# A decoder block on eight cores: all engine orders laid out anew, and one more projection chunk split

### Which function is being tuned?

```python
# 1. gated mixing: cumulative sums in place of attention, then a gated feed-forward
qkv = rms(x) @ w_qkv.T
w = exp(rms(k)); y = sigmoid(rms(q)) * cumsum(w * v) / (cumsum(w) + 1e-6)
u, g = split(y @ w_swiglu.T); x = x + u * silu(g) @ w_out.T
# 2. attention over itself (q, k, v) and over a context (qx, kx, vx), 16 heads, 8 key heads;
#    the inputs of q, k, v, qx are rounded to fp8, q and k are normalised by head
core = softmax(ln(q) @ ln(k).T / sqrt(128)) @ v
xout = softmax(ln(qx) @ ln(kx).T / sqrt(128)) @ vx
x = ln(x + fp8(concat(core, xout) / smooth) @ wproj.T * scales)     # added to the residual
# 3. two of eight low-rank experts on a shared feed-forward
out = mix @ W2 + combine.sum() * b2 + l2                              # normalised again
```

### What was edited?

All orders are replaced: of the weight chunks, of every engine's steps, of the banks. Beyond order, the following moves from engine to engine or changes in number:

| step | before | after |
| --- | --- | --- |
| dummy turns of TensorE | 32 | 24 |
| split chunks of the output projection | 2, 3 | 2, 3, 4 |
| low parts on VectorE / GpSimd | 21 / 7 | 26 / 4 |
| normalisation of heads on VectorE / ScalarE | 6 / 18 | 3 / 21 |
| their shifts, on VectorE | 18 | 21 |
| copies of the turned probabilities on VectorE / ScalarE | 4 / 12 | 0 / 16 |
| sums before the rounding of the attention output, VectorE / GpSimd | 7 / 9 | 6 / 10 |

```diff
-CHUNKS = [("qkv", 0), ("qkv", 1), ("ug", 0), ("ug", 1), ("out", 0), ("k", 0), ("ug", 2), ("vx", 0), ("q", 0), ("k", 1), ("out", 1),
-    ("kx", 0), ("v", 0), ("q", 1), ("ug", 3), ("q", 2), ("v", 1), ("q", 3), ("proj", 0), ("q", 6), ("q", 4), ("kx", 1), ("q", 7),
...
+CHUNKS = [("qkv", 0), ("qkv", 1), ("ug", 0), ("ug", 1), ("out", 0), ("k", 0), ("vx", 0), ("q", 0), ("k", 1), ("kx", 0), ("ug", 2), ("v",
+    0), ("out", 1), ("q", 1), ("ug", 3), ("q", 2), ("v", 1), ("q", 3), ("proj", 0), ("q", 6), ("q", 4), ("kx", 1), ("proj", 4), ("q",
...
-CAT_SUMS = {"dve": [4, 8, 9, 10, 11, 13, 14], "pool": [0, 1, 2, 3, 5, 6, 7, 12, 15]}
+CAT_SUMS = {"dve": [5, 6, 7, 10, 13, 14], "pool": [0, 1, 2, 3, 4, 8, 9, 11, 12, 15]}
...
+        def wait_shifted(eng, item):
+            for by, items in SHIFTED.items():
+                if item in items:
+                    eng.wait_ge(shifted_head[by], items.index(item) + 1)
...
                 load_weights(sp, 1)
+                sp.dma_start(ctx_in[:], a["ctx"]).then_inc(ctx_loaded, 16)
                 load_weights(sp, 2)
-                sp.dma_start(ctx_in[:], a["ctx"]).then_inc(ctx_loaded, 16)
                 load_weights(sp, 3)
+                sp.dma_start(vec[:], a["vec"]).then_inc(vec_loaded, 16)
                 load_weights(sp, 4)
-                sp.dma_start(vec[:], a["vec"]).then_inc(vec_loaded, 16)
...
-                stay_busy(pe, 10, ("ctx",))
+                stay_busy(pe, 4, ("ctx",))
...
                 cumulate_weights(pe, 0)
-                stay_busy(pe, 12, ("ctx",))
+                turn_context(pe)
+                cumulate_values(pe, 0)
+                stay_busy(pe, 8, ("y", 0))
                 cumulate_weights(pe, 1)
-                cumulate_values(pe, 0)
-                turn_context(pe)
+                stay_busy(pe, 2, ("y", 0))
                 turn_y(pe, 0)
                 cumulate_values(pe, 1)
                 gate_up(pe, 0)
+                project(pe, ("vx", 0, 1))
                 gate_up(pe, 1)
                 project(pe, ("vx", 0, 0))
...
                 head_apply(act, ("kx", 1, 1))
-                exponent(act, 11)
                 keep_heads(act, ("q", 5, 1))
-                head_apply(act, ("q", 7, 1))
...
-                keep_probs(dve, 10)
-                row_max(dve, 12)
-                cat_add(dve, 8)
```

More of the change, by code:

```diff
@@ new lines @@
+SPLIT = [("k", 0), ("q", 0), ("k", 1), ("v", 0), ("q", 1), ("v", 1), ("q", 2), ("q", 3), ("q", 4), ("q", 7), ("q", 5), ("q", 6),
+    ("proj", 2), ("proj", 3), ("proj", 4)]
+LOWS = {"dve": [("k", 0, 1), ("q", 0, 1), ("v", 0, 0), ("k", 0, 0), ("v", 0, 1), ("q", 1, 1), ("k", 1, 1), ("q", 1, 0), ("v", 1, 0),
+    ("v", 1, 1), ("q", 2, 0), ("q", 2, 1), ("q", 3, 1), ("q", 3, 0), ("q", 4, 1), ("q", 4, 0), ("q", 7, 0), ("q", 7, 1), ("q", 6, 1),
+    ("q", 5, 1), ("q", 5, 0), ("proj", 2, 1), ("q", 6, 0), ("proj", 2, 0), ("proj", 4, 0), ("proj", 3, 0)], "pool": [("q", 0, 0), ("k",
+    1, 0), ("proj", 3, 1), ("proj", 4, 1)]}
@@ L774, in _ @@
+                turn_probs(pe, 0)
+                project(pe, ("vx", 1, 0))
+                weigh(pe, 0)
+                project(pe, ("k", 0, 1))
+                turn_heads(pe, ("k", 1, 0))
                 project(pe, ("v", 1, 0))
-                score(pe, 1)
                 turn_heads(pe, ("q", 2, 0))
-                project(pe, ("q", 3, 0))
-                project(pe, ("vx", 1, 0))
-                turn_probs(pe, 0)
+                project(pe, ("q", 0, 1))
                 project(pe, ("vx", 1, 1))
-                weigh(pe, 0)
@@ L817, in _ @@
-                turn_probs(pe, 4)
-                project(pe, ("q", 6, 0))
-                weigh(pe, 4)
-                turn_heads(pe, ("q", 3, 1))
+                score(pe, 3)
+                project_out(pe, 0)
+                turn_heads(pe, ("q", 1, 1))
+                turn_probs(pe, 2)
+                project(pe, ("v", 1, 1))
+                score(pe, 4)
+                project(pe, ("q", 7, 0))
+                turn_heads(pe, ("q", 2, 1))
+                weigh(pe, 2)
+                turn_heads(pe, ("q", 4, 0))
@@ L821, in _ @@
+                turn_probs(pe, 3)
+                project(pe, ("q", 3, 1))
+                score(pe, 5)
+                project(pe, ("q", 4, 1))
+                turn_heads(pe, ("k", 1, 1))
+                turn_probs(pe, 4)
+                project(pe, ("q", 5, 0))
+                score(pe, 6)
+                weigh(pe, 3)
+                project(pe, ("q", 5, 1))
+                project_out(pe, 1)
                 turn_probs(pe, 5)
                 score(pe, 7)
-                project(pe, ("q", 6, 1))
@@ L834, in _ @@
+                weigh(pe, 5)
+                turn_probs(pe, 6)
+                score(pe, 8)
+                project(pe, ("kx", 1, 1))
+                turn_heads(pe, ("q", 5, 0))
+                project_out(pe, 2)
+                score(pe, 9)
+                turn_probs(pe, 7)
+                weigh(pe, 6)
+                project(pe, ("q", 6, 1))
                 turn_heads(pe, ("q", 6, 0))
-                project_out(pe, 3)
-                turn_heads(pe, ("q", 7, 0))
-                project_out(pe, 4)
+                turn_probs(pe, 8)
@@ L838, in _ @@
                 score(pe, 10)
                 weigh(pe, 7)
-                turn_probs(pe, 8)
-                project(pe, ("q", 7, 1))
-                project_out(pe, 5)
-                weigh(pe, 8)
+                turn_heads(pe, ("q", 7, 0))
+                project_out(pe, 3)
                 turn_probs(pe, 9)
                 score(pe, 11)
+                project_out(pe, 4)
+                weigh(pe, 8)
+                project_out(pe, 5)
+                turn_probs(pe, 10)
+                turn_heads(pe, ("q", 5, 1))
@@ L846, in _ @@
+                score(pe, 12)
+                project(pe, ("q", 7, 1))
+                weigh(pe, 9)
+                turn_heads(pe, ("kx", 1, 1))
                 project_out(pe, 6)
-                weigh(pe, 9)
-                turn_heads(pe, ("q", 5, 1))
-                turn_probs(pe, 10)
-                score(pe, 12)
+                weigh(pe, 10)
                 turn_heads(pe, ("q", 6, 1))
-                project_out(pe, 7)
-                weigh(pe, 10)
-                turn_heads(pe, ("kx", 1, 1))
@@ L895, in _ @@
                 expert_out(pe, 0)
+                plain(pe, 4)
                 turn_xt(pe, 1)
+                change(pe, 3)
+                turn_choice(pe, 0)
+                base(pe, 4)
                 down(pe, 2)
-                turn_choice(pe, 0)
-                plain(pe, 4)
-                change(pe, 3)
-                base(pe, 4)
                 route(pe, 1)
-                down(pe, 3)
+                expert_out(pe, 1)
                 plain(pe, 5)
-                expert_out(pe, 1)
+                expert_out(pe, 2)
                 change(pe, 4)
                 base(pe, 5)
-                expert_out(pe, 2)
+                expert_out(pe, 3)
+                down(pe, 3)
                 plain(pe, 6)
                 down(pe, 4)
+                base(pe, 6)
                 turn_mask(pe, 0, 1)
                 change(pe, 5)
-                base(pe, 6)
-                expert_out(pe, 3)
+                expert_out(pe, 4)
+                change(pe, 6)
                 plain(pe, 7)
                 down(pe, 5)
-                change(pe, 6)
-                expert_out(pe, 4)
+                turn_mask(pe, 1, 1)
                 base(pe, 7)
                 plain(pe, 8)
-                turn_mask(pe, 1, 1)
+                expert_out(pe, 5)
+                base(pe, 8)
                 change(pe, 7)
                 down(pe, 6)
-                base(pe, 8)
+                turn_weights(pe, 1)
                 plain(pe, 9)
-                expert_out(pe, 5)
+                change(pe, 8)
                 base(pe, 9)
                 down(pe, 7)
-                change(pe, 8)
                 expert_out(pe, 6)
-                turn_weights(pe, 1)
+                plain(pe, 10)
+                expert_out(pe, 7)
                 down(pe, 8)
                 change(pe, 9)
-                plain(pe, 10)
-                expert_out(pe, 7)
-                down(pe, 9)
                 base(pe, 10)
-                plain(pe, 11)
+                low_out(pe, 0)
                 expert_out(pe, 8)
                 change(pe, 10)
+                plain(pe, 11)
+                down(pe, 9)
                 base(pe, 11)
-                turn_choice(pe, 1)
                 expert_out(pe, 9)
                 plain(pe, 12)
-                low_out(pe, 0)
                 change(pe, 11)
@@ L950, in _ @@
                 down(pe, 11)
-                base(pe, 13)
                 change(pe, 12)
                 expert_out(pe, 10)
+                base(pe, 13)
+                down(pe, 12)
+                turn_choice(pe, 1)
+                plain(pe, 14)
                 change(pe, 13)
-                down(pe, 12)
-                plain(pe, 14)
```

(254 more changed lines are left out.)

394 lines of the change are left out of this document (133 added, 261 removed), and 14 rows, old and new, of tables (CHUNKS, PROJECTED, TURNS).

### Where does the old version spend its time?

How to read it: one execution, slowest core, us unless ns; L and a number is a source line. 1 busy time by engine, 2 the same in 40 slices (tenths; PEclk the granted TensorE clock), 3 DMA queues, 4 the chain that set the end, 5 groups by cost and what they waited for, 6 DMA issues and landing times.

```text
span 203.6 us, 3804 instructions; the slowest of 8 cores (201.3 to 203.6 us)
## 1 busy us (share of the span) xinstructions
PE 187.8 (92%) x1100; PEld 154.1 (76%) x1100; DVE 156.0 (77%) x438; ACT 121.1 (60%) x361; POOL 98.6 (48%) x134
## 2 busy tenths in 40 slices
PE   6999999989699899999999979999999979999991
PEld 5776685978486567778878668889897859999980
DVE  0045627789599999999999999899998984795563
ACT  2267434667699779999893928788441333334320
POOL 2041373225649539765899975822423413352321
PEclk9999988999999999999999999999999999999998
DMA  5999970047989920000000292000260000000001
GB/s 109 304 310 310 345 254 3 2 124 200 277 281 328 334 112 2 2 0 3 0 0 3 71 335 113 0 3 0 31 228 5 0 0 3 0 2 5 0 0 52
DMA packets 6355, 21.12 MB, mean 104 GB/s; under 512 B 704, under 2 KB 1088, under 8 KB 6336
## 3 DMA queue, kind: packets, MB, share of 16 engines
q1 hardware_dynamic: 6336, 20.89, 32.3%
HBM read 20.62 MB, written 0.26 MB: 103 GB/s over the span
## 4 chain that ended last, share of the span: by engine, by line
PE 45%; DVE 24%; issue 9%; POOL 9%; DMA 7%; SPq 3%; ACT 2%; POOLq 0%; DVEq 0%; ACTq 0%
PE p_last L609 7%; DMA raw<-in_vx 7%; PE turn L350 4%; PE region L531 4%; POOL head_rstd L1305 4%; DVE head_stats L1578 4%; PE cum L575 3%; PE region L559 3%; PE p_last L559 3%; PE region L653 3%; PE region L543 2%; PE cum L591 2%; DVE fy L1639 2%; SPq L297 2%; PE region L667 2%
## 5 line engine op out<-in xcount | busy, mean ns | idle before, releaser
L1058 ACT ACTIVATE probs<-cum,negmax 128x128 f32<-128x128 f32 x64 | 22.8, 377 | 12.2 <-DVE negmax L1624 12.2
L1305 POOL TENSOR_TENSOR head_rstd<-head_rstd,half_neg 128x4 f32<-128x4 f32 x24 | 27.6, 1151 | 2.0
L1317 POOL TENSOR_TENSOR probs<-probs,precip 128x512 f32<-128x512 f32 x16 | 17.9, 1119 | 16.8 <-DVE precip L1629 16.8
L609 PE MATMUL p_last<-raw,catq 128*128 128x256 f32 x96 | 23.0, 382 | 0.4 <-DVE catq L1659 0.3
L1040 ACT ACTIVATE qn<-region,head_shift,head_rstd 128x128 f32<-128x128 f32 x56 | 21.2, 469 | 1.4 <-PE turn L350 1.0
L609 PEld LDWEIGHTS p_last<-raw,catq 128*128 128x128 f32 x96 | 17.4, 190 | 3.3 <-DVE catq L1659 1.1
L1339 POOL TENSOR_TENSOR part<-act,weight 128x128 f32<-128x128 f32 x16 | 8.0, 503 | 22.5 <-ACT act L1103 13.2
L531 PEld LDWEIGHTS region<-yt,raw 128*128 128x128 f32 x128 | 17.3, 201 | 1.4 <-issue 0.7
L531 PE MATMUL region<-yt,raw 128*128 128x128 f32 x128 | 17.7, 285 | 0.0
L1323 POOL TENSOR_TENSOR fsum<-fy,fstep 128x512 f32<-128x512 bf16 x9 | 11.2, 1244 | 7.0 <-DVE fstep L1536 6.9
L350 PE MATMUL turn<-ident,qn 128*128 128x128 f32 x96 | 13.7, 273 | 0.2 <-ACT fy L1024 0.2
(11 more groups left out here) (229 smaller groups left out, 520.7 us busy)
## 6 DMA issues: line engine op xcount, KB each, us to landing
raw<-in_q SPq DMA_DIRECT2D x8, 512.0 KB, 8.7
raw<-in_proj SPq DMA_DIRECT2D x8, 512.0 KB, 7.7
raw<-in_ug SPq DMA_DIRECT2D x4, 512.0 KB, 11.7
raw<-in_w SPq DMA_DIRECT2D x4, 512.0 KB, 7.9
raw<-in_out SPq DMA_DIRECT2D x2, 512.0 KB, 14.2
raw<-in_k SPq DMA_DIRECT2D x2, 512.0 KB, 14.7
raw<-in_vx SPq DMA_DIRECT2D x2, 512.0 KB, 11.8
raw<-in_kx SPq DMA_DIRECT2D x2, 512.0 KB, 13.7
```

The costliest lines, as they stand in the source:

```text
L609: mm = pe.matmul(p_out[:, t, :], x, w, start=n == 0 and h == 0 and k == 0, stop=n == UNITS - 1 and h == UNIT - 1 and k == len(pairs) - 1, ...
L1058: done = act.activation(probs[:, n % 2, h, :], p_score[:, h, :], ACT.Exp, bias=negmax[:, n % 2, h:h + 1], accum_out=psums[:, n % 2, h:h + 1])
L1305: pool.tensor_tensor(rstd, rstd, half_neg[:, 0:UNIT], ALU.pow).then_inc(rooted, 1)
L1317: pool.tensor_tensor(probs[:, n % 2], probs[:, n % 2], precip[:, n % 2, :].unsqueeze(2).to_broadcast([P, UNIT, P]), ALU.mult).then_inc(p_n ...
```

### What were the times without the change?

| what | before |
| --- | --- |
| median of 3 runs | 206.09 us (205.4 to 206.5) |
| profiled execution, its time / its span | 205.37 us / 203.6 us |
| busy, of the span: TensorE, weight loads | 187.8 us, 154.1 us |
| busy: VectorE, ScalarE, GpSimd | 156.0, 121.1, 98.6 us |
| chain that ended last, by engine | TensorE 45%, VectorE 24%, GpSimd 9%, issue 9%, DMA 7% |
| transfers of weights, slices at 5 to 25 us | 304, 310, 310, 345 GB/s |

### What was expected?

It took VectorE to bound about 66 to 123 us and TensorE 130 to 160; 0.8 + 1.5 + 0.5, near 2.8 us of 206.09, rounded down to 2.4, gave 203.7 us, between 200.8 and 207.0.

### Did it help?

New time over old: 0.9676, so faster.

The kernel after takes 199.06 us (median of four runs, 198.44 to 200.71) against 206.09 us (three runs, 205.4 to 206.5): the ratio of the means is 0.9676, with a 95% interval of 0.959 to 0.976. Longer executions in which cores showed a lowered clock, as one of the kernel before with 219.06 us, are left out of every comparison of times. The experiments ran on other chips, some with only one to three times to compare, so causes are read from sections of the trace.

The account below looks back on a forecast made before the run.

Parts of the forecast that it names:

- VectorE bounds the kernel from 66 to 123 us, TensorE from 130 to 160: Chain of waits mostly through VectorE between about 66 and 123 us; TensorE busy 29.50 of 30 us from 130 to 160.
- One of two units of the newly split projection chunk counts, 0.8 us: Output projection, chunk 4: splitting removes 1.6 us of TensorE work; only the second sequence's unit, about 0.8 us, counts.
- About 3 us come off VectorE, half of it, 1.5 us, reaches the end: VectorE: 4.1 + 2.4 - 3.3, about 3 us less; 1.5 us reaches the end, the rest changes places with GpSimd waits.
- The start gives 0.5 us: Start: first cross-value weights load one place earlier and eight dummy turns go, estimated at 0.5 us saved.
- The expert stage is only reordered: nothing: Later expert stage: only its order changes, so no time was expected from it.
- The reordering is priced at nothing, and the sum rounded down for its risk: Whole kernel: hundreds of steps placed anew without a row pricing them; near 2.8 us rounded down to 2.4.
- The rival: Third gate/up chunk some 7 us later, TensorE waits; five low parts delay projections: 2.5 us beyond savings; slower: chance 0.20.

### Why was the prediction wrong?

The prediction forecast 203.7 us (200.8 to 207.0) and the kernel took 199.06 against 206.09: faster, as forecast, but by 7.0 us in place of 2.4. Its mechanism, work taken off two full engines, was right; what it let that work be worth, and what it put at nothing, was not.

**The main cause.** Of the 7.3 us that the traces lost by the medians of the eight cores, 5.4 came from the attention section (106.4 to 101.0 us, first score matmul to last matmul of the output projection), where TensorE and VectorE are both busy 95% of the time. The change takes work off both, and in its lists most of the saving reaches the end. With seven steps (four copies of probabilities, three normalisations of heads) put back from ScalarE on VectorE the section grew from 101.0 to 104.7 us; with the chunk of the output projection whole again it grew to 102.3; with both it took 105.7, close to the 106.4 of before. The seven steps were worth this in the new lists only: moved in the old order they made the section longer, 108.9 us and 118.2 us in two placements (up to some 5 us of the latter, by estimate, from a granted clock of 0.50 in part of it). Other placements in the old order were not tried.

Step by step:

- *VectorE bounds the kernel from 66 to 123 us, TensorE from 130 to 160.* Too narrow. On core 4 VectorE is busy 100.9 and TensorE 100.7 of the 106.4 us of the whole section, so a saving on either counted almost anywhere in it.
- *One of two units of the newly split projection chunk counts, 0.8 us.* Mis-sized: with the chunk whole again the section was 1.3 us longer, so part of the unit in the stretch called VectorE's counted as well.
- *About 3 us come off VectorE, half of it, 1.5 us, reaches the end.* This is the step that failed. VectorE's busy time in the section fell by 4.9 us (100.93 to 96.04, core 4), not 3, and the seven steps alone, put back, made the section 3.7 us longer. The sum had set five more low parts (3.3 us) against them and then halved the rest. But with the seven steps and the chunk put back, the section was still 0.7 us shorter than before, though VectorE still had four more low parts than before: the new lists bear them. The head shifts (small VectorE steps on 128x4) show part of how: 21 of them took 5.9 us after, 18 took 8.0 before, since fewer of them are held up by GpSimd, as the last part shows.
- *The start gives 0.5 us.* The traces show the first score 1.27 us earlier, and 1.4 on cores 1 and 2, whose granted clock was lowered equally long in both traces (to 0.81 for 15.1 and 15.2 us). With the new start alone in the old kernel the ratio was 0.9955 (0.988 to 1.003), so how much of that is its own stays open.
- *The expert stage is only reordered: nothing.* It took 36.04 us in place of 36.71; 0.7 us was missed. It is the new order's: by the medians the part took 36.03 to 36.05 us in every run with the new lists, whatever was put back in them, and 36.71 to 36.72 in every run with the old ones. Which step of it counts was not tried.
- *The reordering is priced at nothing, and the sum rounded down for its risk.* In the attention section it is worth 0.7 us by itself (up to 0.4 of it transposes that only moved ahead of the section), and far more together with the moves: the same moves cost 2.5 us in the old order, in the better of two placements, and gave 3.7 in the new.
- *The rival: TensorE waits for the third gate/up chunk, and the low parts hold up projections, 208.5 us.* No wait for that chunk stands among the waits of any of the eight cores, and the section became shorter.

### What carries over to other kernels?

Where two engines are each busy 95% of a section, work taken off either can count almost in full: here 3.7 us of section for 4.2 us of VectorE's busy time, and 1.3 us for 1.7 of TensorE's. That holds only if the step's new place in the other engine's list lets its successor start on time. Moving a step to an engine with room is two decisions, who and when: the same seven steps were worth -3.7 us in lists made for them, and +2.5 or +11.8 us in lists that were not (the 11.8 us with part of the section at half the clock). Compare runs of different chips by a section whose granted clock is the same in both, not by the whole time.

### What did the runs show of the hardware that was not expected?

A VectorE instruction can be held up by GpSimd without a semaphore, and the profile books the time as busy. In the run with the seven steps moved in the old order, first VectorE, then GpSimd, core 4 (start, duration, engine, line, instruction):

```profile
89.47 0.99 DVE L1593 SCALAR_TENSOR_TENSOR head_shift<-head_stats,head_rstd 128x4 f32<-128x4 f32 x1
...
97.71 1.22 DVE L1593 SCALAR_TENSOR_TENSOR head_shift<-head_stats,head_rstd 128x4 f32<-128x4 f32 x1 [0.26 <-POOL head_rstd L1312]
```

```profile
89.41 1.03 POOL L1324 TENSOR_TENSOR probs<-probs,precip 128x512 f32<-128x512 f32 x1
...
97.65 1.27 POOL L1320 TENSOR_TENSOR split_late_low<-raw,split_late_high 128x512 fp32r<-128x512 f32 x1
```

Both shifts of 128x4 end 0.01 to 0.02 us after the 128x512 operation of GpSimd that had begun 0.06 us ahead of them (89.47 + 0.99 = 90.46 against 89.41 + 1.03 = 90.44; 98.93 against 98.92). The Trainium skill, "SBUF — State Buffer", section "Who interferes with whom", calls this an exclusive lock between VectorE and GpSimd, and the trace agrees for these operations.

It is no accident of two rows. Over the eight cores, 54 of 144 shifts in the kernel before, 71 of 168 in this run and 24 of 168 in the kernel after began during such a 128x512 operation of GpSimd with over 0.3 us of it left, and ended with it. Where GpSimd's operation had begun only 0.01 us ahead of the shift (8 more cases in each of the first two), the shift was not held and took 0.15 us.

It is not so for every GpSimd operation. In the kernel after, core 4, VectorE then GpSimd:

```profile
50.93 0.15 DVE L1606 SCALAR_TENSOR_TENSOR head_shift<-head_stats,head_rstd 128x4 f32<-128x4 f32 x1
```

```profile
50.82 1.01 POOL L1327 TENSOR_TENSOR head_rstd<-head_rstd,half_neg 128x4 f32<-128x4 f32 x1
```

The same shift ran in 0.15 us while a root (a power of 128x4) that had begun 0.11 us ahead of it on GpSimd went on for another 0.75 us. By the Trainium skill, "SBUF — State Buffer", section "Who interferes with whom", the shift would have waited here too; the measurement decides. So it matters which GpSimd operation is in flight, and an order that puts the small VectorE steps beside the roots, not beside the wide sums and products, saves their waits; the kernel after has three more shifts than before and spends 2.1 us less on them (core 4).
